# A selective-scan block: the time steps of every fourth unit spread by DMA, layer-norm sums on ScalarE, one pair moved to GpSimd

**Profiler page.** The page is one execution under the profiler, slowest core; times in us unless marked ns, Lnnn a source line. Parts: engine busy times, 40 slices in busy tenths (PEclk is TensorE's granted clock), DMA queues, the critical chain, the costliest instruction groups (busy, mean ns, idle before and its releaser), DMA issues.

```text
span 1182.3 us, 13029 instructions
## 1 busy us (share of the span) xinstructions
PE 1060.2 (90%) x3848; PEld 537.0 (45%) x3848; DVE 1020.8 (86%) x1161; ACT 602.5 (51%) x1118; POOL 918.8 (78%) x532
## 2 busy tenths in 40 slices
PE   3576689899998999999999999899999989997978
PEld 1221134446453554545454554446453644445535
DVE  4589899999999999999999999999999999995322
ACT  3455565546655565546655565546655554443120
POOL 1589999878998899878998899878998889785000
PEclk9687689999999999999999999999999999899989
DMA  5998988867668586766667586766676676630000
GB/s 171 216 208 193 232 210 205 179 144 171 165 146 176 119 202 142 164 151 167 161 154 167 120 201 143 165 156 161 161 165 140 141 175 145 137 77 18 1 1 18
DMA packets 99925, 176.38 MB, mean 149 GB/s; under 512 B 13008, under 2 KB 21648, under 8 KB 99600
## 3 DMA queue, kind: packets, MB, share of 16 engines
q1 hardware_dynamic: 97984, 171.32, 63.5%
q0 software_dynamic: 1152, 4.19, 1.0%
q10 hardware_dynamic: 720, 0.04, 0.0%
HBM read 150.34 MB, written 8.39 MB: 134 GB/s over the span
## 4 chain that ended last, share of the span: by engine, by line
PE 60%; issue 11%; DVE 10%; POOL 9%; ACT 6%; DMA 1%; SPq 1%; ACTq 0%; DVEq 0%; POOLq 0%
PE p_r L478 17%; PE p_r L467 13%; PE p_r L473 8%; PE p_y L433 7%; PE p_dt L422 7%; POOL h_s L1026 6%; DVE h_s L817 5%; PE p_r L484 4%; DVE bt_s L800 2%; ACT p_dt L574 2%; POOL bt_s L1002 2%; PE p_r L453 2%; ACT tok L591 1%; PE p_r L457 1%; ACT tok L589 1%
## 5 line engine op out<-in xcount | busy, mean ns | idle before, releaser
L1026 POOL TENSOR_TENSOR h_s<-h_s,c_s 128x1024 f32<-128x1024 f32 x256 | 604.2, 2363 | 94.1 <-DVE h_s L817 77.8
L574 ACT ACTIVATE p_dt<-p_dt,an_s 128x512 f32<-128x512 f32 x512 | 332.3, 659 | 328.3 <-PE p_dt L422 328.2
L422 PE MATMUL p_dt<-kdt,pick_s 128*128 128x512 f32 x512 | 324.5, 659 | 57.4 <-DVE h_s L817 46.2
L817 DVE TENSOR_TENSOR_SCAN h_s<-p_dt,carry,bt_s 128x512 f32<-128x512 f32 x256 | 321.1, 1272 | 7.8 <-ACT p_dt L574 6.1
L817 DVE TENSOR_TENSOR_SCAN h_s<-p_dt,bt_s 128x512 f32<-128x512 f32 x256 | 305.2, 1211 | 25.0 <-ACT p_dt L574 19.2
L478 PE MATMUL p_r<-nT,w_s 128*128 128x512 f32 x512 | 244.0, 605 | 3.1 <-ACT nT L735 3.1
L1002 POOL TENSOR_TENSOR bt_s<-bt_s,b_s 128x1024 f32<-128x1024 f32 x96 | 227.0, 2365 | 9.3 <-DMA xr_s<-xb_s 4.9
L800 DVE TENSOR_TENSOR bt_s<-bt_s,p_b 128x1024 f32<-128x1024 f32 x160 | 192.4, 1202 | 6.7 <-DMA bt_s<-dx_rows 6.7
L422 PEld LDWEIGHTS p_dt<-kdt,pick_s 128*128 128x128 f32 x512 | 99.0, 199 | 206.8 <-DVE h_s L817 115.8
L467 PE MATMUL p_r<-nT,gu_s 128*128 128x512 f32 x352 | 169.0, 604 | 3.3 <-ACT nT L729 3.2
L433 PE MATMUL p_y<-h_s,ysel_s 128*32 128x512 f32 x1024 | 145.8, 643 | 15.0 <-POOL h_s L1026 14.9
(11 more groups left out here) (81 smaller groups left out, 729.2 us busy)
## 6 DMA issues: line engine op xcount, KB each, us to landing
bt_s<-dx_rows SPq DMA_DIRECT2D x512, 256.0 KB, 5.3
kdt<-st_dt SPq DMA_DIRECT2D x64, 128.0 KB, 5.7
tok<-in_x SPq DMA_DIRECT2D x8, 512.0 KB, 7.2
xr_s<-xb_s SPq DMA_DIRECT2D x64, 64.0 KB, 4.4
b_s<-xb_s SPq DMA_DIRECT2D x64, 64.0 KB, 4.9
dx_rows<-dx_s SPq DMA_DIRECT2D x16, 256.0 KB, 4.9
xo<-in_x SPq DMA_DIRECT2D x8, 512.0 KB, 7.1
out<-res POOLq DMA_DIRECT2D x8, 512.0 KB, 5.8
```

The lines of the kernel that those rows point to most:

```text
L422: nc.tensor.matmul(p_dt[DT_BANK[u]][:, :], sel, kdt[:, h, p // 16, :], start=True, stop=True)\
L574: A(p_dt[DT_BANK[u]][:, :], p_dt[DT_BANK[u]][:, :], ACT.Exp, scale=an_s[:, c:c + 1]).then_inc(a_dA, 1)
L817: V.tensor_tensor_scan(h_s[:, u % 8, :], p_dt[DT_BANK[u]][:, :], bt_s[:, u % 16, :], carry[:, u:u + 1] if par else 0.0, ALU.mult, ALU.add) ...
L1026: G.tensor_tensor(h_s[:, two, :], h_s[:, two, :], c_s[:, h, :].unsqueeze(1).broadcast_to([P, 2, T]), ALU.mult)\
```

**Starting point.**

| | before |
|---|---|
| median of three runs | 1182.16 us (1180.35 to 1183.41) |
| the profiled execution, its own time | 1184.15 us |
| its span | 1182.3 us |
| PE busy | 1060.2 us (90%) |
| DVE busy | 1020.8 us (86%) |
| POOL busy | 918.8 us (78%) |
| ACT busy | 602.5 us (51%) |
| moved by DMA | 176.38 MB |

**Reference program.**

```python
x = x + attn(layernorm(x)); x = x + ffn(layernorm(x))
# attn: h = hid + mamba(rmsnorm(hid));  h + down(silu(gate(rmsnorm(h))) * up(rmsnorm(h)))
# mamba, 256 channels x 32 states:
z, xm, B, C, dt_raw = split(u @ in_proj_w.T)
dt = softplus(dt_raw @ dt_proj_w.T + dt_proj_b)
h[t] = exp(dt[t] * A) * h[t-1] + (dt[t] * xm[t]) * B[t]      # per channel and state
y[t] = sum over states of h[t] * C[t]
out = ((y + xm * D) * silu(z)) @ out_proj_w.T
# ffn: fwht(silu(x @ W1.T) * (x @ W3.T)) @ W2.T
```

**Patch.** From the second tile on, units 3, 7, 11, ... of a tile get no spread by TensorE. The rows of dt are written to DRAM (`keep_rows`), read back broadcast over the partitions into a new tile `dtr4_s`, for two units at a time (`load_row_pair`), and `decay` takes the exponential from there into the same PSUM bank. For the tiles from the third on, mean and variance of x are no longer taken by VectorE but by ScalarE: four accumulating copies, then four accumulating squares, slots 51 to 61. POOL_PAIRS goes from 12 to 13 of the 32 pairs of a tile. PLAN and the slots beside it get new numbers: most stages move by at most four slots, and the order of a few neighbours is swapped. Some weight loads and waits at the start move.

The diff; "..." stands for the entries of PLAN.

```diff
--- before.py
+++ after.py
@@ -26,7 +26,7 @@
 EPS = 1e-5
 LAST = TILES - 1
 PAIRS = U // 2
-POOL_PAIRS = [0, 3, 5, 8, 11, 13, 16, 19, 21, 24, 27, 29]
+POOL_PAIRS = [0, 3, 5, 9, 11, 13, 16, 19, 21, 24, 25, 27, 29]
 DVE_PAIRS = [k for k in range(PAIRS) if k not in POOL_PAIRS]
 RUN = 4
 AHEAD = 3
@@ -41,6 +41,17 @@
 
 DT_BANK = [u % 3 for u in range(U - 1)] + [1]
 DT_GAP = [4, 2] + [3] * (U - 3) + [2]
+ROW_UNITS = range(3, U, 4)
+
+
+def by_row(i, u):
+
+    return i >= 1 and u in ROW_UNITS
+
+
+def spreads(i, u):
+
+    return u + 1 if i == 0 else U + (i - 1) * (U - len(ROW_UNITS)) + u + 1 - made(ROW_UNITS, u)
 
 
 def unit_channel(u):
@@ -53,29 +64,30 @@
 MID = {"z", "c1"}
 
 PLAN = [
...
 ]
 
 RING = 3
 X_SLOT = 59
-XL_SLOT = 57
-XO_SLOT = 27
+XL_SLOT = 60
+XO_SLOT = 22
 START_X_SLOT = 38
+SUM_SLOT = 51
 W2_SLOT = 15
-KEPT_SLOT = 8
-DT_STEP = 1
-YG = 35
-Y1 = 2
+KEPT_SLOT = 5
+DT_STEP = -3
+YG = 36
+Y1 = 3
 
 
 def place_steps():
@@ -128,6 +140,7 @@
         xr_s = sb("xr_s", [P, 2, 2, T])
         zs_s = sb("zs_s", [P, 2, T])
         bt_s = sb("bt_s", [P, RUN * 4, T])
+        dtr4_s = sb("dtr4_s", [P, 4, T])
         h_s = sb("h_s", [P, 8, T])
         carry = sb("carry", [P, U])
 
@@ -154,6 +167,8 @@
         nm = sb("nm", [P, 2, 8])
         mb = sb("mb", [P, 2, 8])
         sq = sb("sq", [P, SUB])
+        xs = sb("xs", [P, 2, SUB])
+        pad = sb("pad", [P, D])
 
         p_dt = [bank(f"p_dt{k}") for k in range(3)]
         p_b = bank("p_b")
@@ -165,7 +180,8 @@
                                           "w13")}
         l_x, l_xo, l_out = sem("l_x"), sem("l_xo"), sem("l_out")
         l_xrep = [sem(f"l_xrep{h}") for h in range(2)]
-        l_rows = sem("l_rows")
+        l_rows, l_dt_rows = sem("l_rows"), sem("l_dt_rows")
+        l_row4 = [sem(f"l_row4{k}") for k in range(2)]
         l_dx = [sem(f"l_dx{k}") for k in range(4)]
         l_k = [sem(f"l_k{h}") for h in range(2)]
         l_b = [sem(f"l_b{h}") for h in range(2)]
@@ -185,6 +201,7 @@
         a_sq, a_hn, a_hT, a_gt, a_xn, a_xT, a_ft = (sem(f"a_{n}") for n in
                                                           ("sq", "hn", "hT", "gt", "xn", "xT", "ft"))
         a_ve, a_kept, a_ms, a_ve2 = (sem(f"a_{n}") for n in ("ve", "kept", "ms", "ve2"))
+        a_xs, a_xm, a_xq = (sem(f"a_{n}") for n in ("xs", "xm", "xq"))
 
         v_bt, v_sc, v_st, v_mv, v_zs, v_dtl = (sem(f"v_{n}") for n in ("bt", "sc", "st", "mv", "zs", "dtl"))
         v_yf, v_yz, v_h, v_ga, v_mh, v_x1, v_st2, v_mv2 = (
@@ -195,6 +212,7 @@
         g_hc, g_r, g_r2, g_r3, g_dx, g_hx = (sem(f"g_{n}") for n in ("hc", "r", "r2", "r3", "dx", "hx"))
 
         dx_rows = nc.dram_tensor("dx_rows", [2, 2, P, T], F32).ap()
+        dt_rows = nc.dram_tensor("dt_rows", [2, 2, P, T], F32).ap()
 
         x_t = x.rearrange("b s d -> (b s) d")
         out_t = out.rearrange("b s d -> (b s) d")
@@ -263,14 +281,27 @@
                     sp.dma_start(bt_s[NS * g:NS * g + NS, slot:slot + 4, :], src.partition_broadcast(NS))\
                       .then_inc(l_dx[r % 4], 16)
 
+            def load_row_pair(t, par, q):
+
+                sp.wait_ge(l_dt_rows, ((t - 1) * 2 + q // 4 + 1) * 16)
+                sp.wait_ge(a_dA, t * U + 8 * q - 8)
+                for g in range(GH):
+                    rows_of_g = dt_rows[par, q // 4].rearrange("(a b g) t -> g a b t", a=4, g=GH)[g, 3]
+                    src = rows_of_g[2 * (q % 4):2 * (q % 4) + 2]
+                    sp.dma_start(dtr4_s[NS * g:NS * g + NS, 2 * (q % 2):2 * (q % 2) + 2, :],
+                                 src.partition_broadcast(NS)).then_inc(l_row4[q % 2], 16)
+
             def keep_rows(t, par, h):
 
+                if t >= 1:
+                    sp.wait_ge(a_dt, t * 2 + h + 1)
+                    sp.dma_start(dt_rows[par, h], dt_s[:, :]).then_inc(l_dt_rows, 16)
                 sp.wait_ge(g_dx, t * 2 + h + 1)
                 sp.dma_start(dx_rows[par, h], dx_s[:, :]).then_inc(l_rows, 16)
 
             def load_dt(t, h):
 
-                made_dt, spread_dt = number(t * 2 + h + 1), number((t - 1) * U + UH * (h + 1))
+                made_dt, spread_dt = number(t * 2 + h + 1), spreads(t - 1, UH * (h + 1) - 1) if t else 0
                 sp.wait_ge(a_dth, made_dt)
                 sp.wait_ge(v_dtl, made_dt)
                 if from_tile(t, 1):
@@ -306,22 +337,21 @@
                 sp.wait_ge(a_xb, 1)
                 load_xr(0, 0, 0)
                 load_b(0, 0)
+                load_b(0, 1)
                 keep_rows(0, 0, 0)
                 load_run(0, 0, 0)
                 load_dt(0, 0)
                 load_run(0, 0, 1)
                 load_xr(0, 0, 1)
-                load_b(0, 1)
                 load_run(0, 0, 2)
 
             def load_weights(i, u):
 
-                if i == 0 and u == 44:
+                if i == 0 and u == 48:
                     sp.dma_start(out_s[:, :, :], out_w).then_inc(l_w["out"], 16)
-                if i == 0 and u in (48, 56):
-                    k = (u - 48) // 8
-                    sp.dma_start(gu_s[:, k, :, :], gu_w[:, k, :, :]).then_inc(l_w["gu"], 16)
-                if i == 1 and u == 2:
+                if (i, u) in ((0, 60), (1, 1)):
+                    sp.dma_start(gu_s[:, i, :, :], gu_w[:, i, :, :]).then_inc(l_w["gu"], 16)
+                if i == 1 and u == 6:
                     sp.dma_start(down_s[:, 0:GB, :], down_w[:, 0:GB, :]).then_inc(l_w["down"], 16)
                     sp.dma_start(down_s[0:64, GB, :], down_w[0:64, GB, :]).then_inc(l_w["down"], 16)
                 if i == 1 and u in (10, 18):
@@ -340,6 +370,10 @@
                     if known(i) and i == 0 and u == 2:
                         keep_rows(0, 0, 1)
                         load_dt(0, 1)
+                    if u % 8 == 2:
+                        q = u // 8 + 1
+                        if (units and i >= 1 if q < 8 else units and pre):
+                            load_row_pair(i + q // 8, par if q < 8 else 1 - par, q % 8)
                     if u % 4 == 0:
                         r = u // 4 + AHEAD
                         if (units if r < 16 else pre):
@@ -490,8 +524,9 @@
 
                 if k == 0:
                     pe.wait_ge(w_had, 6)
-                    for stage, n, t in (("uT", 1, 1), ("xb", 0, 1), ("dtr", 0, 1), ("z", 1, 0), ("c1", 0, 0)):
-                        done(stage, n, t)
+                    for r in range(RING):
+                        stage, n = [p for p in PLAN[r::RING] if p[0] in PRE | MID and p[4] < W2_SLOT][-1][:2]
+                        done(stage, n, tile_of(stage, 0))
                 if k >= RING:
                     pe.wait_ge(w_w2c, k - RING + 1)
                 nc.tensor.matmul(ring[k % RING][:, :], had_s, hd_s[:, 4 + k, :], start=True, stop=True)\
@@ -519,14 +554,12 @@
                 for u in range(U):
                     if known(i):
                         weights_there(i, u)
-                    if known(i) and i == -1 and u == ENDS["xb", 0]:
-                        pe.wait_ge(l_w["in"], 16)
                     if known(i) and i == -1 and u == ENDS["dtp0", 0]:
                         pe.wait_ge(l_w["dtw"], 16)
                     if known(i) and i == -1 and u == U - 2:
                         pe.wait_ge(w_pick, 1)
                         pe.wait_ge(l_w["ysel"], 16)
-                    if (units if u + 2 < U else pre):
+                    if not by_row(i + (u + 2) // U, (u + 2) % U) and (units if u + 2 < U else pre):
                         spread(i + (u + 2) // U, (u + 2) % U)
                     if u == 2 and post:
                         sum_states(i - 1, 15)
@@ -536,6 +569,7 @@
                         if on(PLAN[q][0]):
                             dense(q, j, i, par, on)
             pe.wait_ge(l_w["ident"], 16)
+            pe.wait_ge(l_w["in"], 16)
             bodies(pe, body)
 
 
@@ -553,7 +587,6 @@
             act.wait_ge(w_an, 1)
             A(an_s[:, :], an_s[:, :], ACT.Copy, scale=-1.0).then_inc(w_an, 1)
             act.wait_ge(w_an, 2)
-            act.wait_ge(l_w["par"], 64)
 
             def keep_w2(k):
 
@@ -569,9 +602,48 @@
 
             def decay(i, u):
 
-                act.wait_ge(pe_dt, i * U + u + 1)
                 c = UH * (u // UH) + unit_channel(u)
-                A(p_dt[DT_BANK[u]][:, :], p_dt[DT_BANK[u]][:, :], ACT.Exp, scale=an_s[:, c:c + 1]).then_inc(a_dA, 1)
+                if by_row(i, u):
+                    q = u // 8
+                    act.wait_ge(l_row4[q % 2], ((i - 1) * 4 + q // 2 + 1) * 64)
+                    act.wait_ge(v_sc, i * U + u - DT_GAP[u] + 1)
+                    dt_in = dtr4_s[:, u // 4 % 4, :]
+                else:
+                    act.wait_ge(pe_dt, spreads(i, u))
+                    dt_in = p_dt[DT_BANK[u]][:, :]
+                A(p_dt[DT_BANK[u]][:, :], dt_in, ACT.Exp, scale=an_s[:, c:c + 1]).then_inc(a_dA, 1)
+
+            def x_sum(t, s):
+
+                if s == 0:
+                    act.wait_ge(l_x, (t + 1) * 16)
+                    if t > 2:
```

(47 more changed lines are left out.)

**After the run.** Faster: a run takes 2.2% less time than it did.

The changed kernel took 1158.17 us (median of five runs, 1149.84 to 1159.29) against 1182.46 us (1180.35 to 1183.41): ratio 0.9779, 95% interval 0.9759 to 0.9798, 24.3 us less. It differs more from run to run than the kernel before, and the profile is of its fastest run, 1149.84 us, span 1147.0 us.

What follows compares the result with a forecast made beforehand. It took TensorE and VectorE to bound the kernel together, then VectorE. Tiles shorter by 3.4 us, plus 1 us less idle time, were put at 4.3 us, over seven tiles 30 us: 1152 us, between 1137 and 1171 us.

Steps and rivals of the forecast that it cites:

- 4.3 us per tile: Steady state: each tile shorter by this much, over seven tiles 30 us, giving 1152 us.
- its terms, 3.4 and 1 us: Per tile: 3.4 us if idle time stays at 7 us, and 1 us less idle time as TensorE answers sooner.
- VectorE becomes the bound: Steady state after the change: VectorE at about 119 us per tile, TensorE at 118 us, GpSimd at 115 us.
- its 23 us of relief: VectorE's work: 9.6 us from one pair fewer per tile, 13.5 us from statistics and aggregates in six tiles.
- 16 spreads fewer are 6.8 us of TensorE per tile: TensorE's work in each tile: spreads at 0.42 us each dropped, 47 us over seven tiles.
- Start and end hardly change: Outside the steady state: hardly any change in time; the 30 us gain came from seven tiles.
- DMA is a risk for every pair of units: Row loads in SyncE's queue: 56 delays of 0.6 us would cost 34 us, ending at 1186 us; slower had chance 0.07.

**Why the prediction was right in size and wrong in its reason.**

The main cause of the outcome is that 112 spreads left TensorE, in a table of slots made for that. The table alone made the kernel 10.2 us slower (1193.1 us against 1182.9), the spreads by DMA rows alone 6.2 us faster (1176.2 us against 1182.4), and both together 23.5 us faster (1159.4 us). VectorE's relief on top of both (the statistics of x on ScalarE, a thirteenth pair on GpSimd) gave 1158.2 us, 1.2 us that the intervals do not separate.

- **The time, 1152 us, and the range, 1137 to 1171 us.** Measured 1158.2 us. The forecast of 4.3 us per tile (its terms, 3.4 and 1 us, give 4.4) met the 4.4 us of the profiles, 132.0 to 127.6 us, but these came from other sources than those that were added up. That the size agrees so well is luck.
- **VectorE becomes the bound, and its 23 us of relief set what can be gained.** This step failed. With the rows left out the relief gave nothing (1194.4 us with it, 1193.1 us without); with them it gave the 1.2 us above. The prediction judged a tile by its averages, 124.7 us of TensorE and 122.7 us of VectorE in 130 us, as one regime. Cut where VectorE gates y, a tile has two parts. Nearly all of the relief lies in the part from slot 36 (a slot is one of a tile's 64 units) to slot 3 of the next tile. In one tile that part took 61.76 us whether VectorE was busy for 60.65 us or 58.16 us; TensorE was busy for 60.35 us both times. In the next tile the relief took the part from 62.0 to 61.4 us, so it counts there in every other tile only. Without the rows the part stayed at 64.0 us in the one and 64.3 us in the other, with the relief or without. In the part from slot 3 to 36 VectorE is busy for up to 65.0 us of 66.0 us and got no relief but the exchange of one pair for its neighbour.
- **16 spreads fewer are 6.8 us of TensorE per tile.** As a bound on its work this stands. In time it gave 4.9 us per tile under the new table (133.6 to 128.7 us) and 0.8 us under the old one (132.0 to 131.25 us). With the old slots the part from slot 3 to 36 stayed at 66.8 us; what held it there is not shown.
- **The new table was not in the sum at all.** It cost 10 us alone and gained 17 us together with the rows (1176.2 to 1159.4 us). Under it TensorE is busy for 0.9 us more in the part from slot 3 to 36 (64.1 for 63.2 us) and for 0.9 us less in the other. The part from slot 3 to 36 took 69.6 us with the table alone and 66.1 us with the rows. Which of its many entries does this was not tested, and the marks between the parts have moved by a slot with it.
- **Start and end hardly change, and DMA is a risk for every pair of units.** In the steady state the rise of the DMA share from 0.69 to 0.91 (forecast: 0.82) cost nothing: without the row loads each engine's busy time in the same stretch is the same to 0.1 us, ScalarE's to 0.8 us. But without any row load (every fourth unit then decays by a constant) the kernel takes 1150.0 us, so some 8 us of the median are lost to the loads. Without those of the second tile alone it takes 1151.7 us, which puts most of the loss where the loads meet the last weights (a DMA share of 1.06 to 1.07 from 160 to 225 us); the intervals of this run and of the change just overlap. Without the loads the kernel would be 2 us below the forecast instead of 6 us above it. They also go with the spread of the runs, 9.5 us with all loads, 3.9 us without the second tile's and 2.7 us without any. Ahead of the six tiles the pair of profiles differs by 7.6 us; what of the start makes that was not taken apart.

The Trainium skill's page "Perfetto Trace Analysis", section "Optimization Strategy", says that the most-contended engine of a kernel can change over time, and that each such regime can then be optimized within itself as well as interleaved with the others. The trace agrees that it changes: in one part of a tile TensorE is the busiest engine (60.35 of 61.76 us, VectorE 58.16), in the other VectorE (65.00 of 66.01 us, TensorE 62.16).

What stays open: the relief in the old table was not run. The relief's worth of 1.1 us per tile (127.6 us against 128.7) is seen in two profiles and not in the times, and part of it, 0.8 us in the part from slot 3 to 36 of every other tile, has no explanation here. What besides VectorE holds that part at 66 us is only read from the chain that ended last. Whether the slower runs come from the row loads alone or also from a lower granted clock of TensorE (0.947 on average in the slowest, 0.955 in the fastest) is not shown.

**What to carry to other kernels.**

Cut the steady state at its markers before summing busy times: work that is taken from an engine counts only in the stretch where that engine sets the pace, and averages of 96% and 94% for two engines hide which stretch is whose. Look at more than one tile: a pair put back on VectorE cost nothing in one tile's part and 0.7 us in the next tile's. A table of slots and the work that it places are one change; to price the table without the work gave the wrong sign here, a loss of 10 us alone and a gain of 17 us together. New DMA traffic that the steady state absorbs can still cost time where it meets the weights: without the second tile's row loads alone the median fell by 6.5 us, though the intervals just overlap.

**What was not expected of the hardware.**

A DMA share of 0.91 instead of 0.74 over 130 us, at 202 instead of 171 GB/s, left the length of five tiles as it was (637.7 and 637.6 us), and every engine's busy time to 0.1 us, ScalarE's to 0.8 us. An exponential from SBUF to PSUM took 688 ns against 659 ns for one in place in PSUM.
